# Four PSUM banks for the product of two weights, chains dealt out anew, and attention exponentials taken a head at a time

## The diff under test

The two weights' product writes four banks in turn, 0 and 1, then 6 and 7, in place of 0 and 1 alone, so a block waits for the reading out of the block before the last. The parts of the chains move: every second step, and every second block of `vo`. Tiles 6 and 7 are normalized and transposed between the k products of the first six tiles; their loads, and those of tiles 8 and 9, go ahead of the alpha weights' load. The preparation of the LoRA weights (`lb_parts`) moves from the last block to block 1.

In the attention weights GpSimd only masks. ScalarE takes the exponential of each head in an operation of its own, 128 x 128 with a stride of eight, with that head's b - P as its bias. From step 10 on it does so ahead of `decays`. The exponentials of the carried weights move out of `decays` to the next part of the chains.

```diff
         def rm_bank(i):
-            return bank[0] if i < HEAD else bank[4] if i < L else bank[3]
+            if i < HEAD:
+                return bank[(0, 6, 0, 6, 0, 7)[i]]
+            return bank[4] if i < L else bank[3]
+
+        def vo_bank(kb, hf):
+            return bank[6 * (kb % 2) + hf]
...
         def schedule(n):
-            chain = {6: 2, 7: 3, 8: 4}
+            chain = {3: 2, 5: 3, 7: 4, 9: 5}
             for i in range(L):
                 yield i, None, chain.get(i)
-            chain = {2: 5, 3: 6, 5: 7, 6: 8, 7: 9}
+            chain = {0: 6, 2: 7, 4: 8, 6: 9}
             for kb in range(KCH):
                 yield None, kb, chain.get(kb)
...
         def ln_tile(i):
-            t = {1: 7, 3: 8, 5: 9, 7: 10, 8: 11}.get(i) if i < L else i + 2
+            t = {1: 9, 7: 10, 8: 11}.get(i) if i < L else i + 2
...
         def xT_tile(i):
-            t = {1: 6, 3: 7, 5: 8, 7: 9, 9: 10}.get(i) if i < L else i + 1
+            t = {0: 8, 2: 9, 9: 10}.get(i) if i < L else i + 1
...
+            for i in range(HEAD, L):
+                load_x(i)
             load_w("wal", dwal, wal_h, 0)
             load_w("wal", dwal, wal_h, 1)
...
-            for i in range(HEAD, NXH):
+            for i in range(L, NXH):
                 load_x(i)
...
-            def exponents(w):
+            def mask(w):
                 t = pzb[:, (w % 3) * D:(w % 3 + 1) * D].rearrange("p (t h) -> p t h", h=H)
-                b = (w // 2 % 2) * 120 + 32 * (w % 2)
-                e.wait_ge(s_bkc, w // 2 + 1)
                 e.wait_ge(s_pzb[w % 3], 16 * (w // 3 + 1))
-                e.tensor_tensor(t, t, bkc[:, b:b + 8].unsqueeze(1).to_broadcast([128, 128, H]),
-                                op=ALU.add).then_inc(s_arg, 1)
-                e.wait_ge(s_arg, w + 1)
                 e.affine_select(out=t, in_=t, compare_op=ALU.is_ge, fill=-1e30, base=0,
                                 pattern=[[1, 128], [0, H]], channel_multiplier=-1).then_inc(s_msk, 1)
...
             def vo(kb):
                 for hf in range(2):
-                    if kb > 0:
-                        e.wait_ge((s_voa, s_vod)[hf], kb)
+                    if kb >= 2:
+                        e.wait_ge((s_voa, s_vod)[hf], kb - 1)
+                    elif kb == 1:
+                        e.wait_ge((s_qsb, s_prod)[hf], L)
...
-                        ins = e.matmul(bank[hf][:],
+                        ins = e.matmul(vo_bank(kb, hf)[:],
...
             for i in range(HEAD):
                 k(i)
+                if i in (2, 4):
+                    xT(HEAD + i // 2 - 1)
...
             def w_exp(w):
+                t = pzb[:, (w % 3) * D:(w % 3 + 1) * D].rearrange("p (t h) -> p t h", h=H)
+                b = (w // 2 % 2) * 120 + 32 * (w % 2)
+                e.wait_ge(s_bkc, w // 2 + 1)
                 e.wait_ge(s_msk, w + 1)
-                t = pzb[:, (w % 3) * D:(w % 3 + 1) * D]
-                e.activation(out=t, in_=t, func=AF.Exp).then_inc(s_wex, 1)
+                for h in range(H):
+                    e.activation(out=t[:, :, h:h + 1], in_=t[:, :, h:h + 1], func=AF.Exp,
+                                 bias=bkc[:, b + h:b + h + 1]).then_inc(s_wex, 1)
...
                 if c is not None:
+                    if c >= L and 0 <= c - 6 < NS:
+                        w_exp(c - 6)
                     if c % 2 == 0 and 0 <= c // 2 - 1 < NP:
                         decays(c // 2 - 1)
                     if c % 2 == 1 and 0 <= (c - 3) // 2 < NP:
+                        carry_weights((c - 3) // 2)
                         gate_exp((c - 3) // 2)
-                    if 0 <= c - 6 < NS:
+                    if c < L and 0 <= c - 6 < NS:
                         w_exp(c - 6)
...
             for i in range(HEAD):
                 qk(i)
+                if i % 2 == 0:
+                    ln_stats(HEAD + i // 2)
+                else:
+                    norm(HEAD + i // 2)
+            for i in range(HEAD):
                 bq(i)
-            ln_stats(HEAD)
-            norm(HEAD)
...
-                if kb == KCH - 1:
+                if kb == 1:
                     lb_parts()
```

More of the change, by code:

```diff
@@ L196, in build_nc @@
         s_dpz, s_pzb = sem("pz_out"), [sem(f"pzb{i}") for i in range(3)]
-        s_arg, s_msk, s_wex, s_wst = sem("arg"), sem("masked"), sem("wexp"), sem("wst")
+        s_msk, s_wex, s_wst = sem("masked"), sem("wexp"), sem("wst")
         s_wsth = sem("wst_h")
@@ L264, in pool_prog @@
             e.memset(rbx[:], 0.0).then_inc(s_const, 1)
-            for i in range(3, HEAD):
+            for i in range(2, HEAD):
                 load_x(i)
@@ L336, in pool_prog @@
                     if 0 <= c - 5 < NS:
-                        exponents(c - 5)
+                        mask(c - 5)
                     if c == 5:
@@ L373, in q @@
                 e.wait_ge(s_xnt, i + 1)
-                if 2 <= i <= L:
+                if i == HEAD:
+                    e.wait_ge(s_lg, HEAD - 2)
+                if i == L:
+                    e.wait_ge(s_voa, KCH)
+                elif 2 <= i < L:
                     e.wait_ge(s_qsb, i - 1 if i < HEAD else i)
@@ L380, in k @@
             def k(i):
-                if 2 <= i <= L:
+                if i == HEAD:
+                    e.wait_ge(s_lg, HEAD)
+                if i == L:
+                    e.wait_ge(s_vod, KCH)
+                elif 2 <= i < L:
                     e.wait_ge(s_prod, i - 1 if i < HEAD else i)
@@ L389, in alpha @@
                 if i == 0:
+                    e.wait_ge(s_const, 6)
                     e.wait_ge(s_wab, 8)
@@ L414, in rm @@
                     e.wait_ge(s_eal, HEAD)
-                if i > 0 and (i < L or i == NS - 1):
+                if 2 <= i < HEAD:
+                    e.wait_ge(s_lg, i - 1)
+                elif HEAD <= i < L or i == NS - 1:
                     e.wait_ge(s_lg, i)
@@ L636, in vo_out @@
                 e.wait_ge(s_vo, 2 * kb + 1)
-                e.activation(out=wvo_h[:, kb * 1024:kb * 1024 + 512], in_=bank[0][:],
+                e.activation(out=wvo_h[:, kb * 1024:kb * 1024 + 512], in_=vo_bank(kb, 0)[:],
                              func=AF.Copy).then_inc(s_voa, 1)
@@ L653, in decays @@
             def decays(p):
-                po = p % RP
                 e.wait_ge(s_ab, p + 1)
@@ L666, in decays @@
                              bias=pt[:, 127:128]).then_inc(s_ee, 1)
[L667 to L671, removed]
                 e.wait_ge(s_zt, p + 1)
@@ L676, in decays, with carry_weights @@
                 e.activation(out=lnz[:], in_=zt[:, zo:zo + 128], func=AF.Ln).then_inc(s_lnz, 1)
+            def carry_weights(p):
+                po = p % RP
+                if p >= RP:
+                    e.wait_ge(s_ncf, p - RP + 1)
+                e.wait_ge(s_pt, p + 1)
+                for r in (0, 64):
+                    e.activation(out=epr[r:r + 40, po:po + 1], in_=pt[:, 127:128],
+                                 func=AF.Exp).then_inc(s_ep, 1)
                 e.wait_ge(s_pz, p + 1)
@@ L714, in act_prog @@
             e.activation(out=rm_h[:], in_=srm, func=AF.Copy).then_inc(s_rmh, 1)
-            ln_rstd(HEAD)
+            ln_rstd(6)
+            xnt_out(6)
+            ln_rstd(7)
+            xnt_out(7)
+            ln_rstd(8)
             for i, kb, c in schedule(NS + L):
@@ L802, in vo_out @@
                 e.wait_ge(s_vo, 2 * kb + 2)
-                e.tensor_copy(wvo_h[:, kb * 1024 + 512:(kb + 1) * 1024], bank[1][:]).then_inc(s_vod, 1)
+                e.tensor_copy(wvo_h[:, kb * 1024 + 512:(kb + 1) * 1024], vo_bank(kb, 1)[:]).then_inc(s_vod, 1)
             def lb_parts():
@@ L839, in back_out @@
                 if p >= 2:
-                    e.wait_ge(s_arg, 2 * p - 2)
+                    e.wait_ge(s_wex, H * (2 * p - 2))
                     e.wait_ge(s_eer, 2 * p - 2)
@@ L867, in w_sum @@
             def w_sum(w):
-                e.wait_ge(s_wex, w + 1)
+                e.wait_ge(s_wex, H * (w + 1))
                 if w == 0:
@@ L1044, in load_xr @@
                 e.dma_start(xr(j), dx[s, r, :]).then_inc(s_xr[j % 3], 16)
-            for i in range(3):
+            for i in range(2):
                 e.dma_start(xbuf(i), dx[rows(i)[0], rows(i)[1], :]).then_inc(s_xhead[i], 16)
@@ L1065, in sp_prog @@
                     if p >= 2:
-                        e.wait_ge(s_arg, 2 * p - 2)
+                        e.wait_ge(s_msk, 2 * p - 2)
                     for s in range(2):
```

## The program it belongs to

```python
xn = layernorm(x)                                   # x: 16 x 2048 x 1024
q, k = (xn @ W_q.T), (xn @ W_k.T)                   # 8 heads of 64
b = (q * k).sum(-1) / 8
a = -softplus(xn @ W_alpha.T + alpha_b).sum(-1)     # log decay of each head
v = xn @ W_v.T
# per head, in logs: state = exp(a) * state + exp(b) * v
#                    Z     = exp(a) * Z     + exp(b)
# y = sum over heads of state / Z
s = y @ W_o.T
gating = softmax(xn @ router_w.T)
g = silu(xn @ base_w.T + base_b + 2 * sum_e gating_e * ((xn @ lora_A) @ lora_B[e]))
out = x + s * g
```

## Where the time went without the edit

| what | value |
|---|---|
| time, median of 3 runs | 581.12 us (580.66 to 582.02) |
| profiled execution, its own time | 582.1 us |
| span of its slowest core, which the profile shows | 580.6 us |
| PE busy | 522.1 us (90%) |
| DVE busy | 394.4 us (68%) |
| ACT busy | 306.8 us (53%) |
| POOL busy | 249.1 us (43%) |
| PE busy from 160 to 500 us | 329.6 of 340 us |
| PE busy from 100 to 160 us | 45.6 of 60 us |

### One profiled run, no edit

One profiled execution on the slowest core, in us unless ns is written; L12 is line 12 of the kernel. 1 busy time (PEld: TensorE's weight loads), 2 busy tenths in 40 slices (PEclk: granted clock), 3 DMA queues, 4 the chain that ended last, 5 costly groups with the idle time before them and its releaser, 6 DMA issues.

```text
span 580.6 us, 10635 instructions; the slowest of 8 cores (569.7 to 580.6 us)
## 1 busy us (share of the span) xinstructions
PE 522.1 (90%) x2824; PEld 236.5 (41%) x2824; DVE 394.4 (68%) x739; ACT 306.8 (53%) x545; POOL 249.1 (43%) x200
## 2 busy tenths in 40 slices
PE   2797897958799999999999999999999999699996
PEld 1343343424244444444444444444444444244442
DVE  4765567346877777777777786868686657656534
ACT  2423444123376766656565656566666665656521
POOL 8100003145444444444455555555554545477232
PEclk9997899879799999999999999999999999989998
DMA  8999905721434344445445444444332323354331
GB/s 178 224 278 171 205 2 184 145 72 41 141 99 146 126 144 131 140 130 147 146 146 146 143 117 144 145 146 147 113 130 87 130 89 115 112 166 155 113 142 73
DMA packets 25570, 78.49 MB, mean 135 GB/s; under 512 B 7076, under 2 KB 7204, under 8 KB 24744
## 3 DMA queue, kind: packets, MB, share of 16 engines
q1 hardware_dynamic: 22488, 63.66, 34.8%
q0 software_dynamic: 3024, 14.16, 12.2%
HBM read 70.33 MB, written 16.91 MB: 150 GB/s over the span
## 4 chain that ended last, share of the span: by engine, by line
PE 59%; ACT 13%; DVE 13%; issue 11%; DMA 2%; DVEq 1%; ACTq 0%; SPq 0%
PE bank L458 17%; PE bank L368 16%; PE bank L475 13%; PE bank L435 4%; DVE pt L894 3%; DMA xb<-x 2%; ACT area L697 2%; ACT L604 2%; PE bank L507 2%; PE bank L480 2%; DVE pz L920 1%; ACT pzb L691 1%; PE bank L360 1%; ACT L697 1%; ACT al_sb L631 1%
## 5 line engine op out<-in xcount | busy, mean ns | idle before, releaser
L295 POOL TENSOR_TENSOR area<-area 128x1024 f32<-128x1024 f32 x31 | 73.0, 2356 | 205.9 <-DVE area L835 205.9
L458 PE MATMUL bank<-wvo_h,xnt_h 128*128 128x512 bf16 x512 | 122.2, 389 | 13.2 <-ACT al_sb L631 8.2
L475 PE MATMUL bank<-wb_h,xnt_h 128*128 128x512 bf16 x512 | 121.5, 380 | 0.0
L458 PEld LDWEIGHTS bank<-wvo_h,xnt_h 128*128 128x128 bf16 x512 | 49.5, 99 | 74.9 <-issue 25.9
L322 POOL TENSOR_TENSOR pzb<-pzb,bkc 128x1024 f32<-128x1024 f32 x32 | 75.3, 2353 | 10.5 <-DMA pzb<-pzs 10.5
L959 DVE TENSOR_TENSOR area<-bank,bbc 128x512 f32<-128x512 f32 x64 | 43.6, 682 | 44.5 <-PE bank L480 44.0
L475 PEld LDWEIGHTS bank<-wb_h,xnt_h 128*128 128x128 bf16 x512 | 48.5, 98 | 55.0 <-issue 0.8
L325 POOL TENSOR_SCALAR_AFFINE_SELECT pzb<-pzb 128x1024 f32<-128x1024 f32 x32 | 63.7, 1990 | 6.5 <-POOL pzb L322 6.5
L368 PE MATMUL bank<-wq_h,xnt_h 128*128 128x512 bf16 x256 | 62.6, 388 | 2.8 <-DMA wq_h<-wq 1.5
L368 PE MATMUL bank<-wal_h,xnt_h 128*128 128x512 bf16 x256 | 63.5, 393 | 0.0
L368 PE MATMUL bank<-wk_h,xnt_h 128*128 128x512 bf16 x256 | 59.7, 379 | 0.0
(11 more groups left out here) (130 smaller groups left out, 735.4 us busy)
## 6 DMA issues: line engine op xcount, KB each, us to landing
pzb<-pzs SPq DMA_DIRECT2D x32, 512.0 KB, 3.9
area<-x SPq DMA_DIRECT2D x32, 512.0 KB, 3.7
out<-area SPq DMA_DIRECT2D x31, 512.0 KB, 6.0
xb<-x SPq DMA_DIRECT2D x23, 512.0 KB, 5.6
wv_h<-wv POOLq DMA_DIRECT2D x2, 1024.0 KB, 31.1
wo_h<-wo POOLq DMA_DIRECT2D x2, 1024.0 KB, 32.2
wb_h<-wb POOLq DMA_DIRECT2D x2, 1024.0 KB, 12.2
pzb<-x POOLq DMA_DIRECT2D x3, 512.0 KB, 15.2
```

What stands on the lines that cost most here:

```text
L295: e.tensor_tensor(xr(j), xr(j), tb(j), op=ALU.add).then_inc(s_o, 1)
L458: ins = e.matmul(bank[4 + hf][:], xnt(j, kk), wvo_h[:, co:co + 512], start=(kk == 0), stop=(kk == KCH - 1))
L475: e.matmul(bank[6 + hf][:], xnt(j, kk), wb_h[:, co:co + 512], start=(kk == 0), stop=False)
```

## On the chip

The edit saved 4.9% of the run time.

The kernel takes 553.16 us (median, 552.35 to 553.95) where the kernel before took 581.57 us on the same chip: a ratio of 0.951, with a 95% interval of 0.948 to 0.954. It is faster by 28 us.

The account below looks back on a forecast made before the run. TensorE sets the end. About 16 us from the stretch between 100 and 160 us and 1 us from the tail, with the head even, gave 581.1 - 17 = 564 us, between 555 and 574.

Parts of the forecast that it names:

- so little is to be won there: From 160 to 500 us TensorE is busy for 329.6 of 340 us, so hardly any gain was expected.
- room for a longer exponential: Steady part: ScalarE, busy about 66 of 100 us and waiting for VectorE each step, can fit 1.4 us more.
- The weights' product and the chains: Between 100 and 160 us: four banks and chains two blocks apart hide most of 18 us; about 16 come back.
- the stops around the first output: TensorE idle for 2.66 and 1.50 us around the first output, with the LoRA weights leaving its way.
- a stretch at a clock of 0.53: Second idle stretch around the first output: the lower clock was estimated to cost 2 us more.
- The late alpha weights: Head: four x tiles loaded first delay the first alpha product some 9 us; shrinking stalls make it even, give or take 4.
- The price of eight exponentials: Steady part: ScalarE's exponential grows from 1.05 us to eight of about 0.30, 2.4 us a tile.
- The strongest way to a slower kernel: Strided exponentials delay bank reading, 0.7 us in each of 22 steady steps; head loses 5: 585 us; chance of slower 0.07.
- GpSimd's additions: Steady part: GpSimd's 75.3 us of additions go.
- The last stretch: The tail of the kernel: a gain of 1 us was expected.

Follow-up runs that it names:

- the steady change put back: Changed kernel with GpSimd adding b - P, one wide exponential behind decays and carried weights in decays, as before: 575.97 us, 0.989 of the kernel before.

## Looking back

### Why the prediction was wrong

The forecast was 564 us, between 555 and 574, and the kernel took 553.16 where the kernel before took 581.57. The direction was right. Of the 28.2 us that the slowest cores gained, 15.7 came in the product of the two weights and what follows it, which was forecast, and 12.5 in the steady steps, which was not; the rest cancels (1.9 lost ahead of the product, 1.9 won at the end). Counting nothing for the steady steps is the step that failed.

**Where it failed: "so little is to be won there".** TensorE was busy for 329.6 of 340 us in the steady steps, and the forecast put that part at no change, saying only that ScalarE had room for a longer exponential. Yet from step 11 to step 31 the slowest cores went from 304.8 to 292.3 us. TensorE's idle time there went from 9.6 to 0.1 us, and its busy time fell by another 3.0 us, part of it because matmuls that a stop parts take longer than those that run in one go. The waits named the cause before: 8.2 us in 9 waits of an output's second half for ScalarE's read-out of alpha. ScalarE came late to it because it takes its operations in the order of the program. It stood waiting 2.60 and 1.86 us for VectorE's scans and then took an exponential of 1.05 us, which had been ready for 18 us by then, and only behind that came the read-out. The forecast saw these waits, and took them for room only.

The main cause of this half is therefore the order on ScalarE. In the kernel before, with the single wide exponential put ahead of the scans' exponentials and nothing else changed, the steady stretch took 295.4 us in place of 304.9, and the wait for alpha fell from 8.2 to 0.2 us. In the changed kernel with that order undone, the carried weights' exponentials put back among the scans' too, and all else kept, the stretch took 339.4 us and the kernel 614.15.

**The weights' product and the chains: right.** The forecast gave some 16 us to TensorE's stops for ScalarE's read-outs, to the slow matmuls after them, and to the stops around the first output. The losses that it listed add up to 17.7 us and, with its estimate of 2 us for a stretch at a clock of 0.53, to 19.7; it wrote 18 and took 16 of them. That stretch fell by 15.7 us on the slowest cores, and by 13.5 us by the medians of the cores. Four banks are the main cause of this half: with two banks alone put back the stretch grew by 9.9 us and the kernel took 564.84 us. The chains' old places alone cost 3.4 us and gave 556.14 us. The two were not undone together, so how far they overlap isn't shown; nor was the move of the LoRA weights' preparation tried alone.

**The late alpha weights: inside the margin, by luck.** The first alpha product was to come some 9 us later and to cost nothing net, give or take 4 us, since the stalls for tile 6's normalization and for a logits bank would shrink. On the slowest cores the first alpha product began at 50.74 us where it had begun at 43.60; by the medians of the cores the weights' product began at 97.0 us where it had begun at 94.1. But TensorE's stalls for normalized tiles between 36 us and the product grew, from one of 3.1 us to three of 6.7 us together. The wait for the logits bank did shrink, from 2.8 to 0.2 us, and the carried weights did most of that: with their exponentials back among the scans' it was 1.9 us and the product began at 100.7 us by the medians, 6.6 us behind the kernel before and outside the margin. The forecast had not counted on that move. The order of the loads was not tried alone.

**The price of eight exponentials: too low, without effect.** They were put at 2.4 us a tile, eight times the 0.30 us of a 128 x 128 copy. They take 3.44. As they stand in time that ScalarE had spent waiting, neither figure reaches TensorE. The strongest way to a slower kernel was that they hold up ScalarE's read-outs, by 0.7 us a step; with the old order they do, by 1.7 us a step (from step 11 to step 31 339.4 us in place of 304.9, and 614.15 us for the kernel), so the danger was real and the new order met it.

**GpSimd's additions.** No gain in the steady steps was forecast from their removal. With the additions and the wide exponential back, and the order kept, the steady stretch took 295.0 in place of 292.3 us and the kernel 555.06. So the lighter GpSimd and the exponentials a head at a time are together worth 2.7 us there; no run parts the two.

**The last stretch.** It fell by 1.9 us on the slowest cores and by 2.9 us by the medians, where 1 us was forecast; with the steady change put back it is 112.9 us as before, so this gain too comes from that part. The order on ScalarE brings it, not the lighter GpSimd: with the additions and the wide exponential back, and the order kept, the stretch took 109.1 us, less than the 110.0 of the kernel after. With the wide exponential alone moved ahead, in the kernel before, it took 111.9.

### What to carry to other kernels

When the bounding engine is 97% busy, look up what the other 3% wait for before writing the stretch off: here the waits named one read-out, late behind work that could have been done earlier. On an engine that works in program order, as ScalarE did here, put work that is ready ahead of work that waits; a longer operation in waiting time can be cheaper than a short one behind it (3.44 us of exponentials ahead of the wait left TensorE 0.1 us idle in 20 steps, 1.05 us behind it left it 9.6). And where blocks are read out by engines that also serve a chain, a second set of banks buys time for the chain: 9.9 us here.

### What the runs showed of the hardware

VectorE's scan of 40 x 128 took 0.42 us alone and, in the kernel with GpSimd's additions back, 1.75 us where GpSimd's mask of 128 x 1024 had begun 0.44 us ahead of it; it ended at 354.67 us, 0.20 us after the mask. The scan has two inputs in SBUF. The Trainium skill (SBUF — State Buffer, section "Who interferes with whom") says that a VectorE instruction with two SBUF inputs contends with a GpSimd instruction that reads SBUF, and that the order of issue decides which of two blocks the other. The trace agrees: the mask had begun first, and the scan is longer by 1.33 us and ends just after the mask.

An exponential of 128 x 128 with a stride of eight and a bias took 518 ns, and 430 ns each in a row of eight (3.44 us). The bias is part of it: on 40 x 128 the exponential with a bias took 398 ns and those without 295 to 310 ns in the kernel after, with no stride. The Trainium skill (ScalarE: Activation LUTs, section "What ACT_TABLE_LOAD costs") gives about 280 ns and 0.833 ns an element to an activation with a bias from a pointer, and an overlap of about 93 ns; by the page that would be an estimated 387 ns, and 294 in a row. The trace doesn't agree, and the measured 518 and 430 ns decide. The exponential of 40 x 128 with a bias has as many elements a partition and took 398 ns, so some 120 ns go with what else differs: the stride, the 128 partitions, the writing in place. No run separates these.

After a stop of 3.55 us 16 matmuls took 6.45 us at a granted clock of 0.54, and after one of 1.66 us they took 3.61 at the full clock. So a stop cost up to 2.8 us beyond itself, in the kernel with two banks. The length of a stop alone doesn't say whether that happens: in the kernel after, 16 matmuls behind a stop of 2.58 us took 3.61 us at a granted clock of 1.00, and 8 behind the next stop, of 2.40 us, took 3.43 us at 0.53, where 8 take 1.89 at 1.00.
